# Field rows laid chunk by chunk in DRAM: q rows in pieces of 8 KB, A and U rows in pieces of 4 KB

## What was changed

In DRAM the fields lay as 32 rows of 8192 columns, and the replicas (`spread`) as 3 x 128 such rows. Now both lie by chunk: `fields` is 16 x 32 x 512, `spread` is 16 x 128 x 2 x 512 (A and U side by side), and V is an array of its own, `spread_v`, 16 x 128 x 512. The four q rows of a partition are adjacent in DRAM and read as one run of 2048 elements (8 KB), A and U as one run of 1024 (4 KB). The order of the DMA issues and their waits, what lands in SBUF, and all work of the other engines stay. The head's single rows stay pieces of 2 KB, but for the q rows of chunk 2.

```diff
 def q_rows(c):
-    return bass.AP(fields.tensor, c * N, [[0, 16], [4 * S, 8], [S, 4], [1, N]])
+    return bass.AP(fields.tensor, c * 32 * N, [[0, 16], [4 * N, 8], [1, 4 * N]])

 def load_q_row(c, j, loaded):
-    sp.dma_start(qv[:, c, j], bass.AP(fields.tensor, j * S + c * N, [[0, 16], [4 * S, 8], [1, N]])).then_inc(loaded, 16)
+    sp.dma_start(qv[:, c, j], bass.AP(fields.tensor, (c * 32 + j) * N, [[0, 16], [4 * N, 8], [1, N]])).then_inc(loaded, 16)

 def load_head_pairs(c):
-    sp.dma_start(au[0:PAIRS, c % 2, 1], spread[1, 0:PAIRS, cols(c)]).then_inc(au_loaded[c], 16)
-    sp.dma_start(qv[0:PAIRS, c, 4], spread[2, 0:PAIRS, cols(c)]).then_inc(qv_loaded[c], 16)
+    sp.dma_start(au[0:PAIRS, c % 2, 1], spread[c, 0:PAIRS, 1]).then_inc(au_loaded[c], 16)
+    sp.dma_start(qv[0:PAIRS, c, 4], spread_v[c, 0:PAIRS]).then_inc(qv_loaded[c], 16)

 def load_head(c, between=()):
-    sp.dma_start(au[:, c, 0], spread[0, :, cols(c)]).then_inc(head_q01_loaded[c], 16)
+    sp.dma_start(au[:, c, 0], spread[c, :, 0]).then_inc(head_q01_loaded[c], 16)
...
 def load_head2():
-    sp.dma_start(au[:, 0, 0], spread[0, :, cols(2)]).then_inc(au_loaded[2], 16)
-    sp.dma_start(qv[:, 2, 0:4], q_rows(2)).then_inc(qv_loaded[2], 16)
+    sp.dma_start(au[:, 0, 0], spread[2, :, 0]).then_inc(au_loaded[2], 16)
+    sp.dma_start(qv[:, 2, 0:4].rearrange("p j n -> p (j n)"), q_rows(2)).then_inc(qv_loaded[2], 16)
...
 def load_au(c):
-    sp.dma_start(au[:, c % 2], spread[0:2, :, cols(c)].rearrange("a p n -> p a n")).then_inc(au_loaded[fields_of(c)], 16)
+    sp.dma_start(au[:, c % 2], spread[c]).then_inc(au_loaded[fields_of(c)], 16)

 def load_qv(c):
-    sp.dma_start(qv[:, fields_of(c), 0:4], q_rows(c)).then_inc(qv_loaded[fields_of(c)], 16)
-    sp.dma_start(qv[:, fields_of(c), 4], spread[2, :, cols(c)]).then_inc(qv_loaded[fields_of(c)], 16)
+    sp.dma_start(qv[:, fields_of(c), 0:4].rearrange("p j n -> p (j n)"), q_rows(c)).then_inc(qv_loaded[fields_of(c)], 16)
+    sp.dma_start(qv[:, fields_of(c), 4], spread_v[c]).then_inc(qv_loaded[fields_of(c)], 16)

 # host side
-    spread_rows = np.stack([fa[:, 0], uv[:, 0], uv[:, 1]])
+    spread_rows = np.stack([fa[:, 0], uv[:, 0]], axis=1)
-        arrays = {"fields": fields[:, core], "spread": fields[spread_rows, core], **shared}
+        chunks = fields[:, core].reshape(M, -1, N).transpose(1, 0, 2)
+        arrays = {"fields": chunks, "spread": chunks[:, spread_rows], "spread_v": chunks[:, uv[:, 1]], **shared}
```

More of the change, by code:

```diff
@@ L54, with build @@
 L1_PLACE_LOWS = [[0, 0, 0, 0]] * 2 + [[1, 1, 0, 0]] + [[1, 0, 0, 1], [0, 0, 0, 0]] * 4 + [[1, 0, 0, 1], [0, 0, 0, 1], [1, 0, 1, 1], [1, 0, 1, 0], [0, 1, 1, 1]]
-def build(nc, fields, spread, w0, w0swap, w1, takes, b0, b1, outT):
-    S = fields.shape[1]
-    CHUNKS = S // N
+def build(nc, fields, spread, spread_v, w0, w0swap, w1, takes, b0, b1, outT):
+    CHUNKS = fields.shape[0]
+    S = CHUNKS * N
     BATCH = S // DIM
@@ L188, in _ @@
         def _(sp):
-            def cols(c):
-                return bass.ds(c * N, N)
             def q_rows(c):
-                return bass.AP(fields.tensor, c * N, [[0, 16], [4 * S, 8], [S, 4], [1, N]])
+                return bass.AP(fields.tensor, c * 32 * N, [[0, 16], [4 * N, 8], [1, 4 * N]])
             def load_q_row(c, j, loaded):
-                sp.dma_start(qv[:, c, j], bass.AP(fields.tensor, j * S + c * N, [[0, 16], [4 * S, 8], [1, N]])).then_inc(loaded, 16)
+                sp.dma_start(qv[:, c, j], bass.AP(fields.tensor, (c * 32 + j) * N, [[0, 16], [4 * N, 8], [1, N]])).then_inc(loaded, 16)
             def load_head_pairs(c):
-                sp.dma_start(au[0:PAIRS, c % 2, 1], spread[1, 0:PAIRS, cols(c)]).then_inc(au_loaded[c], 16)
-                sp.dma_start(qv[0:PAIRS, c, 4], spread[2, 0:PAIRS, cols(c)]).then_inc(qv_loaded[c], 16)
+                sp.dma_start(au[0:PAIRS, c % 2, 1], spread[c, 0:PAIRS, 1]).then_inc(au_loaded[c], 16)
+                sp.dma_start(qv[0:PAIRS, c, 4], spread_v[c, 0:PAIRS]).then_inc(qv_loaded[c], 16)
             def load_head(c, between=()):
-                sp.dma_start(au[:, c, 0], spread[0, :, cols(c)]).then_inc(head_q01_loaded[c], 16)
+                sp.dma_start(au[:, c, 0], spread[c, :, 0]).then_inc(head_q01_loaded[c], 16)
                 for j in (0, 1):
```

## The computation

```python
for i in range(2):                       # W0: 128 x (32*32), W1: 128 x (64*32)
    z = einsum('bhd,bmd->bhmd', h, x0).reshape(batch, H * M, dim)
    out = relu(einsum('bcd,oc->bod', z, Ws[i]) + bs[i][None, :, None])
    if i == 0:
        h = out[:, :64, :]
        finals.append(out[:, 64:, :])
    else:
        finals.append(out)
return sum(concatenate(finals, axis=1), axis=-1)     # 1024 x 192, fp32
```

## The kernel as it stood

| | before |
|---|---|
| times, two runs | 292.17 and 311.25 us (median 301.71) |
| profiled execution | 293.28 us, span 291.5 us (slowest core) |
| spans of the 8 cores | 282.2 to 291.5 us |
| PE busy | 260.4 us (89%) |
| VectorE, ScalarE, GpSimd busy | 233.8, 220.4, 216.1 us |
| DMA | 25099 packets, 47.05 MB, mean 161 GB/s |
| HBM read | 29.98 MB |
| chain that ended last | PE 70%, DMA 13%, SyncE's queue 8%, VectorE 6% |

### Its profile

How to read it: one execution, slowest core, us unless ns; L and a number is a source line. 1 busy time by engine, 2 the same in 40 slices (tenths; PEclk the granted TensorE clock), 3 DMA queues, 4 the chain that set the end, 5 groups by cost and what they waited for, 6 DMA issues and landing times.

```text
span 291.5 us, 2823 instructions; the slowest of 8 cores (282.2 to 291.5 us)
## 1 busy us (share of the span) xinstructions
PE 260.4 (89%) x880; PEld 168.0 (58%) x880; DVE 233.8 (80%) x188; ACT 220.4 (76%) x441; POOL 216.1 (74%) x78
## 2 busy tenths in 40 slices
PE   7069920899969999999999999999999999999995
PEld 3022400246638676666766676667676767777763
DVE  0137504889499999999999999999999999999970
ACT  1015700299579999999999999999999999898470
POOL 2000301018858899999999999999999999998993
PEclk9869795899997999999999999999999999999999
DMA  3998989999975977998878897868684846060000
GB/s 82 167 210 205 141 77 214 259 270 198 234 186 143 218 200 154 243 181 209 191 192 184 205 177 204 208 183 200 183 193 122 203 117 144 0 148 0 2 0 9
DMA packets 25099, 47.05 MB, mean 161 GB/s; under 512 B 2124, under 2 KB 2316, under 8 KB 25084
## 3 DMA queue, kind: packets, MB, share of 16 engines
q1 hardware_dynamic: 24988, 46.87, 70.9%
q0 software_dynamic: 96, 0.00, 0.0%
HBM read 29.98 MB, written 0.10 MB: 103 GB/s over the span
## 4 chain that ended last, share of the span: by engine, by line
PE 70%; DMA 13%; SPq 8%; DVE 6%; issue 1%; ACT 1%; ACTq 0%; DVEq 0%
PE out L563 20%; PE out L575 15%; PE out L569 15%; PE out L570 15%; DMA qv<-spread 5%; DMA qv<-fields 4%; DMA au<-spread 4%; DVE z L471 3%; SPq L241 1%; DVE z L451 1%; SPq L196 1%; SPq L242 1%; SPq L248 1%; SPq L222 1%; PE out L628 1%
## 5 line engine op out<-in xcount | busy, mean ns | idle before, releaser
L429 POOL TENSOR_TENSOR zl<-z,zh 128x1536 fp32r<-128x1536 f32 (+2 forms) x67 | 208.7, 3146 | 18.2 <-ACT zh L293 17.4
L471 DVE TENSOR_TENSOR z<-p_ps,qv 128x2048 f32<-128x2048 f32 (+1 forms) x63 | 130.9, 2103 | 0.0
L293 ACT ACTIVATE zh<-z 128x1536 fp32r<-128x1536 f32 (+2 forms) x67 | 89.4, 1342 | 9.2 <-DVE z L471 6.1
L569 PE MATMUL out<-zh,w1h 128*128 128x512 f32 x191 | 77.1, 404 | 2.2 <-ACT r L343 2.2
L570 PE MATMUL out<-zh,w1l 128*128 128x512 f32 x191 | 75.2, 394 | 0.0
L575 PE MATMUL out<-zl,w1h 128*128 128x512 f32 x191 | 70.2, 480 | 0.0
L563 PE MATMUL out<-z,w1f 128*128 128x512 f32 x130 | 64.9, 607 | 2.1 <-DVE z L465 1.2
L575 PEld LDWEIGHTS out<-zl,w1h 128*128 128x128 f32 x191 | 36.3, 191 | 24.1 <-issue 17.2
L422 POOL TENSOR_TENSOR w1l<-w1f,w1h 128x512 fp32r<-128x512 f32 x4 | 5.4, 1349 | 51.4 <-ACT w1h L348 51.4
L569 PEld LDWEIGHTS out<-zh,w1h 128*128 128x128 f32 x191 | 36.2, 189 | 12.3 <-ACT r L343 2.6
L570 PEld LDWEIGHTS out<-zh,w1l 128*128 128x128 f32 x191 | 36.1, 189 | 8.9 <-issue 1.0
(11 more groups left out here) (53 smaller groups left out, 209.5 us busy)
## 6 DMA issues: line engine op xcount, KB each, us to landing
p_sb<-h SPq DMA_DIRECT2D x64, 256.0 KB, 4.5
qv<-fields SPq DMA_DIRECT2D x14, 1024.0 KB, 11.1
au<-spread SPq DMA_DIRECT2D x13, 512.0 KB, 5.1
qv<-spread SPq DMA_DIRECT2D x13, 256.0 KB, 11.1
qv<-fields SPq DMA_DIRECT2D x8, 256.0 KB, 8.6
w1f<-w SPq DMA_DIRECT2D x4, 256.0 KB, 11.6
au<-spread SPq DMA_DIRECT2D x3, 256.0 KB, 6.2
p_sb<-w SPq DMA_DIRECT2D x1, 320.0 KB, 8.5
```

The source lines that it names most:

```text
L293: nc.scalar.activation(zh[:, slot(item), some], z[:, slot(item), some], ACT.Copy).then_inc(zh_ready, 1)
L429: nc.gpsimd.tensor_tensor(zl[:, slot(item), some], z[:, slot(item), some], zh[:, slot(item), some].bitcast(F32), ALU.subtract).then_inc(zl ...
L471: nc.vector.tensor_tensor(z[:, slot(item), 0:n], p.unsqueeze(1).to_broadcast([P, n, N]), q[:, 0:n], ALU.mult).then_inc(z_ready, 1)
L569: nc.tensor.matmul(out, wh[j], zh[:, slot(item), j], start=opens and j == 0, stop=False)
```

## Timing with the edit

The edit saved 4.1% of the run time.

| | before | after |
|---|---|---|
| median, us | 293.06 (10 runs) | 280.65 (11 runs) |
| profiled execution / span of the slowest core | 293.28 / 291.5 | 280.78 / 279.0 |
| spans of the 8 cores | 282.2 to 291.5 | 275.4 to 279.0 |
| PE busy | 260.4 | 258.1 |
| DMA pieces (packets) | 25099 | 18059 |

The ratio is 0.9587, 95% interval 0.9549 to 0.9624: faster by 4.1%, 12 us, three times the gain forecast and outside the range.

A forecast was written before the change was run, and what follows sets the result against it. The prediction took TensorE to bound the kernel from 97 us on and the DMA queue to limit the ramp before. A ramp gain of 4.0 us from the profiled 293.3 us gave 289.3 us, range 282.5 to 294.5.

The forecast's parts named there:

- the change acts only before 97 us: From 97 us TensorE is busy 30.00 of 30.00 us, so cheaper transfers can act only on the ramp.
- queue-bound steps of the chain would shrink: Ramp waits and issues, 33.6 us going by the queue's rate, gain 0.2 x 0.6 x 33.6 = 4.0 us.
- the cost of a piece: A field-load piece of 1.9 KB takes 0.132 us of a DMA engine; 8 KB pieces guessed 20% cheaper per byte.
- If the rate is that of memory, the gain is near 0: Ramp loads: if memory and SBUF ports, not pieces, set the rate, gain near 0, time 293 us; no own chance.
- The head loads gain nothing: Loads up to 19.5 us keep their pieces and so gain nothing.
- The risk named, h replicas: 8 KB pieces hold engines 0.53 us, h replicas queue behind; the chain's 33.6 us grow a fifth, 300 us; slower 0.06.

## Review

### Why the prediction was right about where the change acts and wrong about how much and why

The forecast was 289.3 us, range 282.5 to 294.5; the kernel took 280.65.

**The main cause.** The kernel before read each chunk's q rows in 2 KB runs that lay exactly 32 KB apart in DRAM, and 16 partitions asked for the same 32 runs. In that pattern, with 8 cores loading at once, the loads of the first chunks ran at 160 GB/s a core (mean of 8 cores, 30 to 45 us) with the DMA engines 94% busy. The change breaks the pattern, the rate rises to 236 GB/s, and on the slowest core the products of chunk 4, behind which both kernels go at one pace, start 12.4 us earlier. It is the pattern and not the number of pieces: with only the pitch changed to 34 KB, all pieces still 2 KB, the kernel took 0.966 of the time before; with all pieces 2 KB but a chunk's data close together, 0.963; with the full change 0.959. Each part of the pattern is needed. With the 32 KB pitch kept but a separate copy in DRAM for each of the 16 replicas, the time was 0.958 of before. With the q rows shared and strewn as before, but in runs of 8 KB that lie 128 KB apart, it was 0.957: longer runs are one way out of the pattern, as a padded pitch is another.

**That the change acts only before 97 us: right.** From the products of chunk 4 to the end both kernels take about 214.2 us, and TensorE is busy 29.7 to 30.0 of 30 us from 97 us to 247 us in both.

**That queue-bound steps of the chain would shrink: right; by how much: wrong.** The forecast took 33.6 us of the chain of work that ended last (three DMA issues by SyncE of 9.0 us together, a wait of 11.27 us for A and U of chunk 3 and one of 13.33 for V of chunk 4) and gave them a gain of 4.0 us, by a guess that 8 KB pieces spend 20% less engine time per byte on 60% of the traffic. They shrank to 2.50 + 10.57 + 9.86 = 22.9 us, a gain of 10.7. The step that failed is the cost of a piece. It was the mean of the whole run, 0.132 us for 1.9 KB, which hid 0.24 us on the slowest core between 30 and 45 us (0.18 on the mean of the 8 cores); and the saving was tied to making fewer and longer pieces, where nearly all of it came with all 25099 pieces kept (ratio 0.963 with a chunk's data close together, 0.966 with the 34 KB pitch).

**"If the rate is that of memory, the gain is near 0": wrong.** The rate did hang on the memory's side, on where in DRAM the rows lie (160 GB/s with the q rows 32 KB apart, 228 with 34 KB and nothing else changed), and that was why the gain was large: the change moves the data too. The forecast held what the memory gives for a constant. The profile page of the kernel before had the sign, DMA share in tenths and GB/s by slices of 7.3 us:

```profile
DMA  3998989999975977998878897868684846060000
GB/s 82 167 210 205 141 77 214 259 270 198 234 186 143 218 200 154 243 181 209 191 192 184 205 177 204 208 183 200 183 193 122 203 117 144 0 148 0 2 0 9
```

The fifth and sixth slice (29 to 44 us) have a share of 9 and 8 tenths but 141 and 77 GB/s, where the ninth moves 270 at 9 tenths or more. In the kernel before all pieces of field loads have one size, so a low rate at a high share doesn't come from it; that points to the source or the destination of those loads. That was there to be read.

The DMA page of the Trainium skill (DMA: Bandwidth & Descriptors, Latency and other measured facts) tells of copies between HBM tensors that lose up to half of their rate at row pitches of large powers of two (207 GB/s at 512 KiB, 103 at 4 MiB) and get it back with a pad of 4 KiB (214 at 4 MiB). The runs here show the like at a far smaller pitch, 32 KB with a pad of 2 KB (160 to 228 GB/s), but only for short rows that many partitions share. That page of the Trainium skill takes channels of the memory that lock-stepped streams hit together for the reason and calls that an inference; no run here looks at channels either, so this remains open.

**"The head loads gain nothing": wrong by 1.7 us on the slowest core, right on the mean.** The single q rows of chunks 0 and 1 keep their 2 KB pieces, but their rows also left the 32 KB pitch. On the slowest core the relu of chunk 0 starts at 22.20 and not 23.88 us, but on the mean of the 8 cores it starts at 21.1 us and before at 21.4, and cores of one kernel differ by more (18.6 to 23.9 us before, 19.8 to 22.2 after). With a copy in DRAM for each replica it starts at 19.1 us (17.8 to 19.7), so the sharing of rows did cost something in the head, which the change leaves.

**The risk named, h replicas (the layer's h, copied by DMA to all partitions) stuck behind 8 KB pieces: not seen.** Their median time to landing was 4.4 us, before 4.5.

**The new place and the 4 KB pieces of A, U and V bring nothing that the times show.** With these alone changed the ratio was 1.006 (0.999 to 1.012), with the q rows alone 0.959, as with all changed. In the profiles the products of chunk 4 start, on the mean of the 8 cores, at 65.6 us with the q rows alone and at 63.2 with all changed, so a small gain behind the repaired q loads isn't ruled out.

**What stays open.** Whether the longer pieces add anything: the times with 2 KB pieces close together and with 8 KB pieces differ by about 1% or less, and the intervals of the ratios overlap. Whether 8 KB runs escape the pattern because they lie together in DRAM or because each is one piece: no kernel read 8 KB runs, 128 KB apart, in pieces of 2 KB. Whether the pattern slows a core that loads alone: all runs are on 8 cores.

### What to carry to other kernels

Where DMA engines are near fully busy at a rate well below what they reach elsewhere with the same pieces, look at the addresses: try to pad short source rows that lie at one power-of-two pitch and are read by many partitions each, or to lay them together; both worked here. Do this in stretches where the engines that compute wait; here the repair is worth 12 us on the slowest core in the ramp and nothing behind it. And when a change alters two things (length and place), forecast each by itself: the one not meant may carry the gain.

### What the runs showed of the hardware

- A pitch of 32 KB is enough to slow HBM reads of 2 KB runs when 16 partitions share each: 160 GB/s a core over 30 to 45 us (mean of 8 cores), 228 with the rows 34 KB apart. Runs of 8 KB, shared alike and 128 KB apart, came at 244.
- A pitch of 32 KB with a row for each partition did no harm that the times show: changing it for A, U and V gave 1.006, and reading q from 16 copies at the 32 KB pitch ran at 250 GB/s.
- Reading 16 copies in place of one row 16 times took 171 us of each DMA engine in place of 207 (193 after the change), with HBM read at 29.98 MB in all three: repeated reads of one row aren't served more cheaply, here they were dearer.
- An issue by SyncE grew from about 1.4 to 3.0 us when loads in front were slow; with the same number of pieces and faster loads it was 1.41. It is no sure sign: with the 16 copies one issue (of V) took 2.78 us though that core's loads ran at 238 GB/s.
